# A store issued three weight pieces later, and three low parts in front of another eviction

## The diff under test

The store of the third job is issued behind the load of piece 8 instead of behind the load of piece 5. On VectorE the low parts of pieces 0 to 2 (`w_lo(0)` to `w_lo(2)`, the first `lora_A` and router pieces) stand in front of the eviction of unit 62 instead of unit 63; the low parts of the first two slices (`h_lo`) stay in front of that of unit 63.

```diff
             load_piece(4)
             load_piece(5)
-            store_job(2)
             for i, (g, kind, s, pc) in enumerate(PIECES):
                 if 1 <= i < N_PIECES - RAW + 1:
                     load_piece(i + RAW - 1)
+                if i == 3:
+                    store_job(2)
                 if i == 4:
                     for a in range(2):
                         sp.wait_ge(x1_stored[a], 16 * NB * 2)
...
                 if s in EVAC_AT:
-                    if EVAC_AT[s] == M * ITS - 1:
+                    if EVAC_AT[s] == M * ITS - 2:
                         for i in range(HI - 1):
                             w_lo(i)
+                    if EVAC_AT[s] == M * ITS - 1:
                         for k in range(EARLY_H):
                             h_lo(k)
                     evac(EVAC_AT[s])
```

## What the kernel has to compute

```python
q1 = fake_quant(layernorm(x)); q2 = fake_quant(ctx_4096)      # 2 x 1024 x 2048, 2 x 2048 x 2048
x  = x + tanh(g_xattn) * (q1 @ q2)
h  = layernorm(x)
base   = h @ base_W.T                                         # 2048 x 2048
logits = h @ router_W.T                                       # 8 experts
w      = top-2 of softmax(logits), renormalised, as a dense 8-vector per token
mid    = (h @ lora_A[e]) * w[e]                               # rank 16, for every expert e
out    = x + tanh(g_ffn) * (base + 2 * sum_e mid[e] @ lora_B[e])
```

## Baseline

| | before |
|---|---|
| time, median of 3 runs | 1067.26 us (1065.82 to 1067.79) |
| the profiled execution's own time | 1065.73 us |
| its span | 1064.0 us |
| TensorE busy | 1021.6 us (96%) |
| VectorE busy | 795.3 us (75%) |
| ScalarE busy | 481.8 us (45%) |
| GpSimd busy | 208.4 us (20%) |
| HBM traffic over the span | 249 GB/s |

### Its profile

The page is one execution under the profiler, slowest core; times in us unless marked ns, Lnnn a source line. Parts: engine busy times, 40 slices in busy tenths (PEclk is TensorE's granted clock), DMA queues, the critical chain, the costliest instruction groups (busy, mean ns, idle before and its releaser), DMA issues.

```text
span 1064.0 us, 13135 instructions
## 1 busy us (share of the span) xinstructions
PE 1021.6 (96%) x5048; PEld 770.6 (72%) x5072; DVE 795.3 (75%) x1089; ACT 481.8 (45%) x503; POOL 208.4 (20%) x123
## 2 busy tenths in 40 slices
PE   2999999999799999999999999999999999999998
PEld 1444444444688888888877888898788889888887
DVE  7999897996559663757778668968867897855554
ACT  6864785340342222234444445644444564433432
POOL 2345554579515152400000000000000000000000
PEclk9999999999999999999999999999999999999999
DMA  8794599655689878553776876768588585668765
GB/s 342 293 397 186 226 358 383 227 197 209 245 302 336 307 262 305 204 188 124 202 300 184 277 270 197 268 191 310 185 279 273 187 280 182 199 201 301 243 198 179
DMA packets 85198, 265.89 MB, mean 250 GB/s; under 512 B 7312, under 2 KB 15504, under 8 KB 77456
## 3 DMA queue, kind: packets, MB, share of 16 engines
q1 hardware_dynamic: 67472, 231.50, 62.3%
q10 hardware_dynamic: 17664, 33.56, 8.8%
HBM read 214.70 MB, written 50.33 MB: 249 GB/s over the span
## 4 chain that ended last, share of the span: by engine, by line
PE 74%; DVE 13%; DMA 6%; ACT 4%; issue 3%; POOL 0%; ACTq 0%; SPq 0%; DVEq 0%; POOLq 0%
PE acc L1395 17%; PE acc L1397 17%; PE acc L1396 17%; PE acc L1380 12%; DVE w_lo L1089 3%; PE aT_psum L1465 2%; DMA w_stage<-in_wt 2%; DMA ctx_stage<-in_ctx 1%; PE aT_psum L1443 1%; PE aT_psum L1444 1%; ACT ctx_u L757 1%; DVE S_lo L1229 1%; DMA x_scratch<-x_group_odd 1%; DVE c_acc L1199 1%; DVE bn_chunks L974 1%
## 5 line engine op out<-in xcount | busy, mean ns | idle before, releaser
L1089 DVE TENSOR_TENSOR w_lo<-w_stage,w_hi 128x1024 fp32r<-128x1024 f32 x200 | 250.2, 1263 | 160.1 <-ACT w_hi L807 159.5
L807 ACT ACTIVATE w_hi<-w_stage 128x1024 fp32r<-128x1024 f32 x200 | 209.4, 1058 | 335.0 <-PE acc L1397 266.3
L1395 PE MATMUL acc<-w_hi,S_hi 128*128 128x512 f32 x384 | 151.4, 394 | 2.7 <-DVE w_lo L1089 2.3
L1397 PE MATMUL acc<-w_hi,S_lo 128*128 128x512 f32 x384 | 149.8, 390 | 0.0
L1396 PE MATMUL acc<-w_lo,S_hi 128*128 128x512 f32 x384 | 149.5, 389 | 0.0
L1380 PE MATMUL acc<-ctx_quant,aT_even 128*128 128x512 bf16 x501 | 113.2, 384 | 1.6 <-ACT aT_even L765 0.6
L1395 PE MATMUL acc<-w_hi,A_hi 128*128 128x512 f32 x288 | 114.0, 396 | 0.3
L1397 PE MATMUL acc<-w_hi,A_lo 128*128 128x512 f32 x288 | 112.4, 390 | 0.0
L1396 PE MATMUL acc<-w_lo,A_hi 128*128 128x512 f32 x288 | 112.2, 390 | 0.0
L1380 PE MATMUL acc<-ctx_quant,aT_odd 128*128 128x512 bf16 x499 | 111.0, 379 | 0.7
L699 POOL TENSOR_TENSOR t_job<-t_job 128x1024 f32<-128x1024 f32 x32 | 83.9, 2621 | 111.1 <-DMA t_job<-in_wt 109.8
(11 more groups left out here) (182 smaller groups left out, 1616.1 us busy)
## 6 DMA issues: line engine op xcount, KB each, us to landing
w_stage<-in_wt SPq DMA_DIRECT2D x104, 512.0 KB, 4.7
w_stage<-w_sums_scratch SPq DMA_DIRECT2D x96, 512.0 KB, 4.3
ctx_stage<-in_ctx SPq DMA_DIRECT2D x32, 1024.0 KB, 7.8
t_job<-in_wt SPq DMA_DIRECT2D x8, 2048.0 KB, 11.2
w_sums_scratch<-t_job SPq DMA_DIRECT2D x8, 2048.0 KB, 11.9
c_acc<-x_scratch SPq DMA_DIRECT2D x32, 512.0 KB, 5.5
out<-c_acc ACTq DMA_DIRECT2D x64, 256.0 KB, 5.5
x_rows<-x_scratch SPq DMA_DIRECT2D x11, 1024.0 KB, 8.0
```

What stands on the lines that cost most here:

```text
L807: ins = act.activation(wh[i % HI][:, :], raw[:, :], ACT.Copy)
L1089: ins = dve.tensor_tensor(low[:, :], raw[:, :], high[:, :].bitcast(F32), ALU.subtract)
L1395: pe.matmul(out_, lh, rh, start=first, stop=False, skip_group_check=onto)
L1397: return pe.matmul(out_, ll, rh, start=False, stop=final, skip_group_check=onto)
```

## Expected

TensorE was taken to bound the kernel, standing still at the seam; gains of 4.32 + 1.56 + 1.44 = 7.3 us, with piece 9 some 1.5 us late, net 5.8 us, gave 1061.3 us, range 1059.0 to 1064.0.

## Measured

Run time stayed within half a per cent, down by 0.32%.

The changed kernel took 1064.7 us (median of 22 runs, 1060.78 to 1068.3) against 1067.55 us (median of 22 runs, 1064.46 to 1073.37) for the kernel before in the same comparison. The ratio is 0.9968, 95% interval 0.9955 to 0.998: faster by 3.4 us (2.1 to 4.8), a gain of 0.3% that is clear of the noise, where 6.0 had been forecast (1067.26 to 1061.3).

What follows compares the result with a forecast made beforehand.

Steps and rivals of the forecast that it cites:

- its sum of terms: Seam between stage one and second product: 4.32 + 1.56 + 1.44 = 7.3 us gained, net 5.8 us after piece 9's lateness.
- The store does hold up piece 6: Sync queue: with the store behind piece 8, pieces 6 and 7 land in time; the 4.32 us wait before slice 8 goes.
- The low parts move into idle time: VectorE before the last but one eviction: three low parts fill its idle time; the 1.44 us before the first router matmul goes.
- Piece 9 lands some 1.5 us late: Sync queue: the store's 2 MB stand before piece 9, needed before the last two slices; landing some 1.5 us late.
- The fall of the clock goes with the old wait: TensorE at slices 8 and 9: the slower starts after the long wait, 1.56 us more, should go.
- Nothing takes it back later: After the seam: TensorE is nearly always busy, so nothing should take back the net 5.8 us.
- The strongest way to the other side: Seam: store delays pieces 8 and 9, clock drops again, low parts delay the eviction; about 1068.5 us; slower given 0.03.

## Looking back

### Why the prediction was half right

**The main cause.** The kernel gained 3.4 us (ratio 0.9968, 0.9955 to 0.998) and not the 6.0 forecast (its sum of terms was 5.8), because the 2 MB store of the third job still stood in front of a piece that the seam between the stages needs. Behind piece 5 it delayed piece 6 (9.15 us to land, TensorE idle for 4.32 us before slice 8); behind piece 8 it delayed piece 9 (9.56 us to land, TensorE idle for 3.93 us before slice 14). With the store behind piece 10 instead, and all else as in the changed kernel, the wait is 0.2 us, and the seam from the eviction of unit 61 to the first `base_W` matmul takes 30.4 us in both its profiles, against 38.38 before and 35.53 and 34.74 in the changed kernel. In time that kernel is some 2.9 us faster than the changed one (an estimate from 14 and 34 runs, 1.2 to 4.5), so the cause is shown in full in the seam and in part in the time. Moving the wait by itself brought little: with the store alone moved behind piece 8 the seam is 1.62 us shorter and the ratio 0.9987 (0.9969 to 1.0004).

**The store does hold up piece 6: right.** The forecast was that the 4.32 us would go once the store no longer stands before pieces 6 and 7. They went. With only the store moved behind piece 8, no wait before slice 8 is left either.

**The low parts move into idle time: right.** The forecast was 1.44 us. The three low parts now run from 267.51 to 272.2 beside GpSimd, in part while VectorE would wait for TensorE, and the first router matmul comes 1.69 us earlier after unit 61. The gain is only kept if no transfer gates the seam behind it: with the low parts moved and the store left in its old place the ratio is 1.0007 (0.9993 to 1.0022); with the store behind piece 10 they shorten the seam by 2.01 us (32.36 to 30.35), though the times of those two kernels do not show it (ratios 0.9943 without and 0.9951 with the low parts moved).

**Piece 9 lands some 1.5 us late: the step that failed.** The forecast let piece 9, the load behind the moved store, cost 1.5 us. ScalarE waited 4.20 us for it and TensorE 3.93. The trace before the change had the landing time: a load behind this store took 9.15 us. In the changed kernel piece 9 left at 286.19, which with 9.15 us gives 295.3, and ScalarE could have used it at 291.6: 3.8 us late. Rows of the kernel before give nearly the same, as an estimate. Without its waits slice 0 would have started at 275.04 (276.48 less 1.44); at 1.44 us a slice, slice 7 is done and the buffer of piece 9 free at 286.6, and slice 14 starts at 295.2. The split of piece 9 began 3.06 us ahead of slice 14 (300.09 and 303.15 in the chain of the kernel before, below), so it is due at 292.1, and 286.6 with 9.15 us is 295.7: 3.6 us late. The forecast cited the 9.15 us and still put the lateness at 1.5 us, without setting issue, landing and need side by side.

```profile
300.09 1.07 ACT w_hi L807
...
303.15 0.36 PE acc L1443
```

**The fall of the clock goes with the old wait: wrong.** The forecast took the 1.56 us that the lower clock had cost as gained. The new wait was followed by a fall as well: the granted clock was 0.78 and 0.58 in the two stretches behind it, and slices 14 and 15 took 3.54 us where they take 2.09 us when there is no wait. That is 1.45 us back.

**The sum.** From slice start to slice start the changed kernel gains 8.03 us up to slice 13: 1.69 at the first router matmul, 4.56 where the old long wait stood (4.32 of it the wait), 1.54 in the two slices behind it, where the clock no longer falls, and 0.24 in small gaps. From slice 13 to the first `base_W` matmul it gives 5.18 us back: 3.73 at slice 14 (a wait of 3.93, where one of 0.19 stood before) and 1.45 by the clock. That leaves the 2.85 us by which the seam is shorter. The 8.03 us are also what the seam gains with the store behind piece 10, where nothing is given back. Had the forecast kept its gains and priced the new wait from the rows of the kernel before, 7.3 - 3.6 - 1.56, it would have come to 2.1 us, closer than the 5.8 us that it stated.

**Nothing takes it back later: right as a rule, not for each execution.** In six of eight profiles the time from the first `base_W` matmul to the end is 758.1 to 759.3 us. In two it is 763.0 and 762.7, with TensorE waiting 1.4 to 1.7 us at a time for rows of the next group. In the changed kernel's own profile the first such wait followed an output store of 9.95 us, which held up a residual load and the weight pieces behind it. That profile is therefore longer than the one before although its seam is shorter. Why it comes in some executions stays open.

**The strongest way to the other side: it came in part.** It had the store delay pieces 8 and 9, the clock fall again, the low parts delay the eviction, and all be given back. Piece 9 and the clock went that way and gave back 5.18 of the 8.03 us. Piece 8 left ahead of the store, at 283.30 against 283.68, and ScalarE did not wait for it; the eviction of unit 62 came 1.85 us later and held nobody up.

### What to carry to other kernels

When a large store is moved back in a queue of loads, find its next victim: for each load behind it, set issue time plus the landing time that the trace shows behind that store against the moment at which the consumer reaches it, and go on until the result is earlier than the need. Here that was behind piece 10, two pieces further on, where TensorE had enough work in hand: ScalarE still waited 5.13 us for piece 11, and TensorE did not. Count what TensorE's clock costs after a wait with the wait: here it came back with a new wait of 3.93 us in place of the old one of 4.32.

### What the runs showed of the hardware

- Waits of TensorE of 3.2 to 4.3 us in the seam were each followed by a stretch at the lower clock (granted clock down to 0.50); waits of 1.4 to 1.5 us there were not (1.00). The length of the lower stretch differs: it cost 1.56 us in the kernel before and 1.45 us in the changed one, and about 2.7 us in the kernel with the low parts alone, after a wait as long as that of the kernel before (4.32 us).
- Without any change to stage one's program, the eviction of unit 61 started at 266.7 to 270.4 us in eight profiles. Single executions of the changed kernel spread by 7.5 us (1060.78 to 1068.3), so that a gain of 3 us needs a fixed point in the trace to be read.
